# A gated graph network on one core: another order of the last steps, and loops written out

## What was changed

The loops of all engines are written out: `run` calls each step with a constant index, and waits and slots no longer come from registers. In the last step TensorE makes p_in ahead of p_z; p_z is made in two halves of columns, in two banks (p_z2 is p_y), and the transposes of step 78's state stand between the halves. The last gate z, the product z*h and the new state follow in halves. VectorE's queue of the last steps is ordered anew. Step 76's result is summed and masked on GpSimd, as its residual already was, and its store is issued by ScalarE, later in the program.

```diff
         def run(eng, step):
-            for loop, a, b in STRETCHES:
-                if loop:
-                    with eng.Fori(a // GP, b // GP) as i:
-                        for k in range(GP):
-                            step(i * GP + k, a + k)
-                else:
-                    for s in range(a, b):
-                        step(s, s)
+            for k in range(-PREP, STEPS + 3):
+                step(k)
...
+EARLY = 1
+LAST_SPLIT = STEPS - DIRECT - 1
...
+        p_z2 = p_y
...
# TensorE
+            def last_state(i, o, c0, c1):
+
+                wait(pe, s_hnew, o + 1 + (c0 > 0))
+                wait(pe, s_yd, i - 1)
+                for c in range(c0, c1):
+                    t = nc.tensor.transpose(p_last[i][:, c * 128:(c + 1) * 128],
+                                            h[:, slot(o), c * 128:(c + 1) * 128], ident[:, :])
+                t.then_inc(s_ty, 1)
...
+                    if k == STEPS - 1:
+                        wait(pe, s_u, k)
+                        products(p_in, 2, V, (ahi, alo), True, True).then_inc(s_pin, 1)
+                        wait(pe, s_z, k)
+                        products(p_z, 1, WT, (hi, lo), True, False, slice(0, N))
+                        products(p_z, 1, V, (ahi, alo), False, True, slice(0, N)).then_inc(s_pz, 1)
+                        last_state(EARLY, *LAST[EARLY])
+                        products(p_z2, 1, WT, (hi, lo), True, False, slice(N, COLS))
+                        products(p_z2, 1, V, (ahi, alo), False, True, slice(N, COLS)).then_inc(s_pz, 1)
+                        return
...
# ScalarE
+            def last_gate(i):
+
+                _, cols = cuts(STEPS - 1)[i]
+                wait(act, s_pz, STEPS + i)
+                wait(act, s_hnew, STEPS - 2)
+                nc.scalar.activation(z[(STEPS - 1) % 2][:, cols], (p_z, p_z2)[i][:, cols], ACT.Sigmoid,
+                                     bias=bias_z[:, :], scale=scales[:, 2:3]).then_inc(s_z, 1)
...
                     for i, cols in cuts(k - 1):
...
+                        candidate(k - 1, i, cols)
+                    if k == STEPS:
+                        last_gate(1)
...
+                if k == STEPS - 1:
+                    last_gate(0)
+                elif real(k):
...
+                if k == LAST_SPLIT + 4:
+                    o, w = LAST_SPLIT, LAST_SPLIT % 2
+                    wait(act, s_y, end_count(o) + 1)
+                    act.dma_start(out_v[slot(o)], y[w].rearrange("p (c d) -> p c d", c=CH)
+                                  ).then_inc(s_out[w], 16)
...
# VectorE
-                if end(k - 3) and split(k - 3):
...
+                if end(k - 3) and k - 3 < LAST_SPLIT:
...
+            def last_steps(k):
+
+                one, two = cuts(STEPS - 1)
+                o, c0, c1 = LAST[EARLY]
+                sums(STEPS - 1)
+                last_result(EARLY, o, c0, c0 + 2, c1)
+                minus_n(k, *one)
+                new_state(k, *one)
+                last_result(EARLY, o, c0 + 2, c1, c1)
+                minus_n(k, *two)
+                new_state(k, *two)
...
# GpSimd
+                if k == LAST_SPLIT + 2:
+                    o, w = LAST_SPLIT, LAST_SPLIT % 2
+                    wait(pool, s_hn[w], 16 * (half(o) + 1))
+                    wait(pool, s_out[w], 16 * half(end_count(o)))
+                    parts = hN[:, slot(o), :, :, :].rearrange("p t c d -> p t (c d)")
+                    nc.gpsimd.tensor_tensor(y[w], parts[:, 0, :], parts[:, 1, :], ALU.add).then_inc(s_ysum, 1)
+                if k == LAST_SPLIT + 3:
+                    o, w = LAST_SPLIT, LAST_SPLIT % 2
+                    wait(pool, s_ysum, end_count(o) + 1)
+                    y_chunks = y[w].rearrange("p (c d) -> p c d", c=CH)
+                    nc.gpsimd.tensor_tensor(y_chunks, y_chunks,
+                                            mask_t[:, bass.ds(slot(o) * CH, CH)].unsqueeze(2)
+                                            .to_broadcast([128, CH, D]), ALU.mult).then_inc(s_ym, 1)
+                if k == LAST_SPLIT + 4:
+                    residual(LAST_SPLIT)
...
+                    for i, cols in cuts(k):
+                        wait(pool, s_z, k + 1 + i)
+                        wait(pool, s_hnew, k - 1)
+                        nc.gpsimd.tensor_tensor(zh[k % 2][:, cols], z[k % 2][:, cols], h[:, slot(k), cols], ALU.mult
+                                                ).then_inc(s_zh, 1)
```

More of the change, by code:

```diff
@@ L203, in wait @@
         def wait(eng, s, count):
-            if isinstance(count, int) and count <= 0:
+            if count <= 0:
                 return
@@ L212, in group, with slot @@
             return k // GSTEPS
-        def slot(s, k):
-            return (s & (GP - 1)) + GP * group(k)
+        def slot(k):
+            return k % GP + GP * group(k)
         def half(s):
@@ L239, in end, with end_count, prepared @@
             return real(k) and k % GSTEPS >= GLAST
-        def end_count(s, k):
-            return s - GLAST * (group(k) + 1)
+        def end_count(k):
+            return k - GLAST * (group(k) + 1)
         def first(k):
             return real(k) and k % GSTEPS < GP
[L249 to L256, removed]
+        def prepared(k, stage, later=None):
+            if k < GP:
+                q = k + PREP - stage
+                return (q, q % 2) if 0 <= q < GP else None
+            at = k - GP - (stage if later is None else later)
+            if at >= 0 and at % GSTEPS < GSTEPS - GP and at % GP == 0 and at < STEPS - GSTEPS:
+                return at % GSTEPS // GP + GP * (group(at) + 1), 0
             return None
@@ L263, in before @@
         def before(q):
-            return q - 1 if isinstance(q, int) and q < GP else q
+            return q - 1 if q < GP else q
         def run(eng, step):
-            for loop, a, b in STRETCHES:
-                if loop:
-                    with eng.Fori(a // GP, b // GP) as i:
-                        for k in range(GP):
-                            step(i * GP + k, a + k)
-                else:
-                    for s in range(a, b):
-                        step(s, s)
+            for k in range(-PREP, STEPS + 3):
+                step(k)
         @block.sync
         def _(sp):
[L280 to L288, removed]
             def to_nodes(pair):
@@ L314, in first_parts, with step @@
                     wait(sp, s_ht0, 16 * q)
-                    to_features(pair_of(q)).then_inc(s_ht0, 16)
-            def step(s, k):
-                if k >= -1 and (p := prepared(s, k, 0)):
+                    to_features(q).then_inc(s_ht0, 16)
+            def step(k):
+                if k >= -1 and (p := prepared(k, 0)):
                     load_adj(*p)
@@ L321, in step @@
                         load_x(p[0] + 1)
-                first_parts(s, k)
+                first_parts(k)
                 if split(k - 1):
-                    o, w = s - 1, (k - 1) % 2
+                    o, w = k - 1, (k - 1) % 2
                     wait(sp, s_lo, o + 1)
                     wait(sp, s_hn[w], 16 * half(o))
-                    to_nodes(slot_of(o, k - 1)).then_inc(s_hn[w], 16)
-                if -PREP + 1 < k < -1 and (p := prepared(s, k, 0)):
+                    to_nodes(slot(o)).then_inc(s_hn[w], 16)
+                if -PREP + 1 < k < -1 and (p := prepared(k, 0)):
                     load_adj(*p)
@@ L331, in step @@
                     load_x(GP)
-                if end(k - 3) and split(k - 3):
-                    o, w = s - 3, (k - 3) % 2
-                    e = end_count(o, k - 3)
+                if end(k - 3) and split(k - 3) and k - 3 != LAST_SPLIT:
+                    o, w = k - 3, (k - 3) % 2
+                    e = end_count(o)
                     wait(sp, s_y, e + 1)
-                    sp.dma_start(out_v[slot_of(o, k - 3)], y[w].rearrange("p (c d) -> p c d", c=CH)
+                    sp.dma_start(out_v[slot(o)], y[w].rearrange("p (c d) -> p c d", c=CH)
                                  ).then_inc(s_out[w], 16)
@@ L400, in setup, with aggregate @@
                                      ).then_inc(s_pe_setup, 1)
-            def aggregate(s, k):
+            def last_state(i, o, c0, c1):
[5 more added lines that the diff above has]
+                t.then_inc(s_ty, 1)
+            def aggregate(k):
                 if not real(k + 1):
                     return
-                a, w = s + 1, (k + 1) % 2
-                pair = slot(a, k + 1)
+                a, w = k + 1, (k + 1) % 2
+                pair = slot(a)
                 if first(k + 1):
@@ L426, in step @@
                 for i, (o, c0, c1) in enumerate(LAST):
[L427 to L433, removed]
+                    if o == k - 2 and i != EARLY:
+                        last_state(i, o, c0, c1)
                 if k < 0:
-                    aggregate(s, k)
+                    aggregate(k)
                 if k == -1:
@@ L440, in step, with products @@
                 if real(k):
```

(182 more changed lines are left out.)

27 lines of the change are left out of this document (13 added, 14 removed).

## What the kernel has to compute

```python
h = relu(layernorm(x))                       # x: 32 graphs x 256 nodes x 128 features, f32
A = (adj != 0)
for l in range(5):
    m = h @ weight[l]
    agg = einsum('bij,bid->bjd', A, m)
    gi, gh = agg @ w_ih.T + b_ih, h @ w_hh.T + b_hh
    r = sigmoid(gi_r + gh_r)
    z = sigmoid(gi_z + gh_z)
    n = tanh(gi_n + r * gh_n)
    h = (1 - z) * n + z * h
out = x + h * mask
```

## Baseline

| | before |
|---|---|
| time, median of 3 runs | 420.43 us (419.81 to 420.66) |
| the profiled execution's own time | 420.66 us |
| its span | 418.8 us |
| PE busy | 395.1 us (94%) |
| DVE busy | 344.3 us (82%) |
| ACT busy | 305.2 us (73%) |
| POOL busy | 248.6 us (59%) |
| granted TensorE clock, mean | 0.994 |

### Profiler output for the unedited kernel

The page is one execution under the profiler, slowest core; times in us unless marked ns, Lnnn a source line. Parts: engine busy times, 40 slices in busy tenths (PEclk is TensorE's granted clock), DMA queues, the critical chain, the costliest instruction groups (busy, mean ns, idle before and its releaser), DMA issues.

```text
span 418.8 us, 7765 instructions
## 1 busy us (share of the span) xinstructions
PE 395.1 (94%) x2119; PEld 208.0 (50%) x2119; DVE 344.3 (82%) x658; ACT 305.2 (73%) x489; POOL 248.6 (59%) x225
## 2 busy tenths in 40 slices
PE   4879999999999999999999999999999999999993
PEld 3335555454545554454544554545554555555551
DVE  5999888888898878888898888787889867776677
ACT  4767868696867778787866796878776777677662
POOL 2645656565678556575677665655568754445532
PEclk9999999999999999999999999999999999999997
DMA  7743556345834735353634554544544532322223
GB/s 204 204 92 51 131 74 148 75 125 102 127 75 110 168 77 125 75 125 77 148 65 107 127 110 97 127 117 95 104 87 94 98 62 55 69 53 50 50 52 100
DMA packets 125124, 42.22 MB, mean 101 GB/s; under 512 B 99046, under 2 KB 125100, under 8 KB 125100
## 3 DMA queue, kind: packets, MB, share of 16 engines
q1 hardware_dynamic: 124208, 41.50, 46.5%
q10 hardware_dynamic: 892, 0.43, 0.4%
HBM read 13.34 MB, written 4.19 MB: 42 GB/s over the span
## 4 chain that ended last, share of the span: by engine, by line
PE 53%; DVE 14%; DMA 11%; issue 8%; ACT 7%; POOL 4%; DVEq 1%; SPq 1%; ACTq 0%; POOLq 0%
PE p_agg L419 10%; DMA hT<-hN 9%; PE p_z L451 5%; PE p_z L450 5%; PE p_z L449 5%; PE p_r L449 5%; PE p_r L451 4%; PE p_r L450 4%; POOL hN L792 3%; ACT h L518 3%; PE p_hn L450 3%; PE p_hn L449 3%; PE p_hn L451 3%; DVE ru L767 2%; DVE p_y L700 2%
## 5 line engine op out<-in xcount | busy, mean ns | idle before, releaser
L812 POOL TENSOR_TENSOR hT<-h,hT 128x512 f16<-128x512 f32 x77 | 89.1, 1157 | 106.8 <-ACT hT L556 106.8
L819 POOL TENSOR_TENSOR zh<-z,h 128x512 f32<-128x512 f32 x80 | 107.6, 1344 | 4.4 <-ACT z L560 4.4
L419 PE MATMUL p_agg<-A,hN 128*128 128x256 f16 x640 | 82.9, 273 | 0.2 <-POOL hN L792 0.2
L419 PEld LDWEIGHTS p_agg<-A,hN 128*128 128x128 f16 x640 | 62.5, 98 | 25.0 <-POOL hN L792 0.7
L549 ACT ACTIVATE agg<-p_agg 128x512 f16<-128x512 f32 x80 | 47.7, 596 | 32.0 <-PE p_agg L419 31.6
L560 ACT ACTIVATE z<-p_z,bias_z,scales 128x512 f32<-128x512 f32 x80 | 61.7, 771 | 7.1 <-PE p_z L451 7.1
L719 DVE TENSOR_TENSOR ru<-ru,p_in 128x512 f32<-128x512 f32 (+1 forms) x81 | 54.6, 676 | 14.2 <-PE p_in L451 14.0
L556 ACT ACTIVATE hT<-h 128x512 f16<-128x512 f32 x77 | 48.3, 627 | 23.9 <-DVE h L708 22.2
L543 ACT ACTIVATE ru<-p_r,bias_r,scales 128x512 f32<-128x512 f32 x80 | 60.9, 761 | 0.4 <-PE p_r L451 0.2
L767 DVE SCALAR_TENSOR_TENSOR ru<-p_hn,bias_hn,ru 128x512 f32<-128x512 f32 x80 | 59.2, 741 | 0.5 <-ACT ru L543 0.5
L678 DVE TENSOR_TENSOR agg<-p_agg,agg 128x512 f16<-128x512 f32 x80 | 54.4, 680 | 0.0
(11 more groups left out here) (120 smaller groups left out, 763.2 us busy)
## 6 DMA issues: line engine op xcount, KB each, us to landing
adj_in<-in_adj SPq DMA_DIRECT2D x16, 512.0 KB, 3.8
out<-adj_in SPq DMA_DIRECT2D x15, 256.0 KB, 2.5
xs<-in_x SPq DMA_DIRECT2D x14, 256.0 KB, 3.9
hN<-hT SPq DMA_TRANSPOSE x77, 3.1
xs<-in_x SPq DMA_DIRECT2D x1, 512.0 KB, 3.9
h<-in_L_gnn_weight SPq DMA_DIRECT2D x1, 320.0 KB, 5.2
hT<-hN SPq DMA_TRANSPOSE x16, 3.0
out<-h SPq DMA_DIRECT2D x2, 128.0 KB, 1.8
```

The source lines that it names most:

```text
L419: t = nc.tensor.matmul(p_agg[w][:, b * N:(b + 1) * N], hN[:, pair, part, 2 * b + hf, :], A[:, pair, 2 * b + hf, :], start=(m == 0), stop=( ...
L812: nc.gpsimd.tensor_tensor(hT[:, pair, 1, :], h[:, pair, :], hT[:, pair, 0, :], ALU.subtract).then_inc(s_lo, 1)
L819: nc.gpsimd.tensor_tensor(zh[k % 2][:, :], z[k % 2][:, :], h[:, slot(s, k), :], ALU.mult).then_inc(s_zh, 1)
```

## Timing with the edit

Faster: a run takes 1.0% less time than it did.

| | before | after |
|---|---|---|
| time, median of 6 runs each | 420.63 us (419.81 to 420.74) | 416.17 us (415.39 to 417.08) |
| ratio to before, 95% interval | | 0.9898 (0.9884 to 0.9912) |
| profiled execution's own time, span | 420.66, 418.8 us | 415.39, 413.6 us |
| start of step 79's aggregate | 403.04 us | 398.36 us |
| from there to the end of the span | 15.76 us | 15.24 us |

The change is about 4.5 us faster, more than twice the forecast. The two times in the middle of the table say where: of 5.2 us of span, 4.68 us had been won before the last steps began, and 0.52 us was won in them. The profiled execution of the kernel after is the fastest of its six, so these 5.2 us are somewhat more than the 4.46 us between the medians.

The account below looks back on a forecast made before the run. TensorE was taken to set the pace up to about 406 us, then VectorE's queue. From 420.4 us, 1.7 us for the tail and 0.2 us for the loops were subtracted, giving 418.5 us, range 417.3 to 419.9 us.

Parts of the forecast that it names:

- The loops: 0.2 us forecast: Writing the loops out in full: little to win on back-to-back TensorE, counted as 0.2 us.
- The bound: On TensorE, written-out loops could win at most part of the 8.9 us of waits for the aggregate's low part.
- The prediction's way to end slower: Longer straight program: one more 0.56 us wait per former loop pass, 12 in all, adds 6.7 us; slower by over 0.2%: 0.07.
- The last steps: 1.7 us forecast: Tail from about 406 us: f16 sum and masking leave VectorE's queue for GpSimd, giving 1.7 us after 0.2 us taken back.
- 1.94 us reckoned: VectorE's queue in the tail: the sum of two parts and the masking hold it 1.34 and 0.60 us, 1.94 together.
- GpSimd had the room for both: GpSimd in the tail: three operations of about 1.34 us fit beside the products with z; only that pair's store comes later.
- The 0.2 us taken back for a gap ahead of the last new state: Tail: gate, tanh and GpSimd product following each other in halves leave a gap before the last new state, costing 0.2 us.

## Afterwards

### Why the prediction was right about the way and wrong about the size

The forecast was 418.5 us, 1.9 us faster: 1.7 us from the last steps and 0.2 us from writing the loops out. The kernel took 416.17 us. The direction was right, and both terms of the sum were off, in opposite ways.

*The loops: 0.2 us forecast, 2.75 us measured.* This is the step that failed, and the main cause of the measured outcome. With the loops written out and nothing else, the kernel took 417.77 us against 420.52 us before (ratio 0.9926, interval 0.9901 to 0.9951). The prediction reasoned that TensorE works back to back, so that the loops could give at most part of the 8.9 us that TensorE waits for the low part of an aggregate, and it put that part at 0.2 us. The bound was sound, the 0.2 us had no reason behind it: nine of the 16 waits stood one step behind a loop pass, each in a step of 5.23 to 5.42 us where 4.76 us is normal, 5.2 us in all above the normal. Placing the waits in time would have shown it.

The way from a loop to TensorE is long. The next group's pair goes through a copy on ScalarE, the low part on GpSimd, a DMA transpose and a sum on VectorE. In a loop the sequencers of these engines had register operations between one piece of the chain and the next, and the chain from the copy to the sum took 5.59 us instead of 5.03 us. The sum stood ahead of the step's new state in VectorE's queue, so all that followed was late, the aggregate's low part too, and TensorE waited 0.3 to 0.5 us. That the loops reach the time through this sum is supported by two more measurements. With the loops kept and the sum put to the end of its step, the nine steps took 4.76 us and the kernel 418.96 us; with the sum there and the loops written out it took 418.86 us. Moving the sum did not bring the gain in the loops' stead, though: the waits went one step further, since the sum then ran beside GpSimd and took 1.58 us. Which part of the register work costs the most was not tried.

*What it gives back.* One of the nine steps got longer, to 6.42 us: its transposes took 4.87 us instead of 3.04 us, with three packets of instructions on the DMA queues beside them. Three kernels with the loops written out and the sum in its place show it, with 4.87, 5.07 and 5.10 us; none with loops does. That the packets are the cause is read from their position and was not tested, and one measurement speaks against packets alone: with the loops written out and the sum late the same three lay beside these transposes, which took 3.5 us. The prediction's way to end slower, that a longer program would cost a wait of 0.56 us at each of 12 passes, is seen once instead of 12 times, with 1.66 us.

*The last steps: 1.7 us forecast, 0.8 us measured.* With all of the change but the loops the kernel took 419.70 us (ratio 0.9984, interval 0.9970 to 0.9998). Taking the f16 sum and the mask out of VectorE's queue did about what was said: 1.65 us up to the last sums, of 1.94 us reckoned. GpSimd had the room for both. What was overlooked is where the operation behind them, the residual of the same result, would stand: it ran beside VectorE's second half of the last state, which took 1.37 us where the first half took 0.42 us, on the path that sets the end. The operation ahead of that took 0.58 us instead of 0.41 us, beside the second half of the product z*h on GpSimd. With the residual moved ahead of the last two products on GpSimd, the last state took 0.42 us again and the kernel 418.71 us, 1.0 us less and 1.8 us less than before. So the mechanism was right, and its price lacked this term. The 0.2 us taken back for a gap ahead of the last new state is not there: in the profile after, that operation began at 408.46 us, right behind the one that ended at 408.42 us. The trace of before had a sign of the overlap: the f16 sum that the change takes away took 1.42 us there, beside a product on GpSimd, and 0.75 us on the mean of its 13 times.

The two parts, 2.75 and 0.8 us, make 3.6 us of the 4.35 us between 420.52 and 416.17 us. The rest is within the interval of the first, which is 2.1 us wide. The granted clock is a likely part of it: of the four executions with only the loops written out, the two with a mean granted clock of 0.992 took 418.06 and 418.49 us, the two with 0.995 and 0.997 took 416.56 and 417.49 us. In the trace of the first, TensorE's granted clock was 0.50 from 31 to 34 us, where it was 1.00 before the change; behind that, between the aggregates of steps 5 and 79, it gains 3.55 us, which with 0.8 us makes 4.35 us. That is one trace, and the runs don't settle it further.

### What to carry to other kernels

Place the bottleneck engine's waits in time before pricing a change that touches every step: waits that come at the same step of each loop pass belong to the loop, even if their releaser is an engine far from its branch. When work moves to an engine with room, check what will run beside it at its new time, for its neighbours' operations can grow; of 1.8 us that the new last steps could give, 1.0 us was lost to one overlap. And before moving a late operation to a place where it waits for nothing, look at what runs there.

### What the runs showed of the hardware

VectorE operations whose inputs both lie in SBUF were stretched beside GpSimd's two-input operations: from 0.42 to 1.37 us for 256 columns of the last state, from 0.69 to 1.58 us for the sum of the transposed state's two parts when it stood late in its step, and GpSimd's product beside that took 1.72 us instead of 1.27 us. With one input in PSUM a VectorE operation kept its length beside GpSimd, as the new state of step 78 with 0.69 us in the kernel after, beside GpSimd's mask. The Trainium skill, SBUF — State Buffer, section Who interferes with whom, says that a VectorE instruction with two SBUF inputs contends with a GpSimd instruction that reads SBUF, and that the order of issue decides which of the two blocks. By that rule, the trace agrees: the residual had begun first and ended at 408.10 + 1.44 = 409.54 us, and the state ended at 408.46 + 1.37 = 409.83 us, shortly behind it.

With the loops written out, the profile counts 17 and 18 instruction packets on two DMA queues, where it counts 11 and 13 with loops, and one group of three fell on the transposes that took 4.87 us. The Trainium skill, Runtime: NRT & Kernel Launch, section Instruction fetch mechanics, says that instructions come in blocks of 16 KiB and that a crossing is "mostly hidden". One of the two queues agrees with the block, 0.28 MB in 17 packets; the other does not, with 0.15 MB in 18, about half a block for each. As to hiding, all steps behind loop passes but one stayed at 4.76 us in the kernel after, and that one, with three packets beside its transposes, took 1.66 us more.
